# Weighting V for heads 1 to 3 on GpSimd in place of VectorE in a two-layer graph attention kernel

### What is the reference?

```python
def _L1_gnn_ref(x, adj, W, a, gamma, beta):
    h = (x @ W).reshape(N, H, D)                       # H = 4, D = 32
    si = jnp.einsum('nhd,d->nh', h, a[:D, 0])
    sj = jnp.einsum('nhd,d->nh', h, a[D:, 0])
    e = si[:, :, None] + sj.T[None, :, :]
    e = jnp.where(e > 0, e, 0.2 * e)
    e = jnp.where(adj[:, None, :] > 0, e, -9e15)
    attn = jax.nn.softmax(e, axis=-1)
    out = jnp.einsum('nhm,mhd->nhd', attn, h).reshape(N, H * D)
    ...
    return gamma * (out - mu) * jax.lax.rsqrt(var + LN_EPS) + beta
...
h = jnp.maximum(_layernorm(x), 0.0); x = x + _L0_gnn_ref(h, adj, ...)
h = jnp.maximum(_layernorm(x), 0.0); x = x + _L1_gnn_ref(h, adj, ...)
```

### What was edited?

GpSimd gets a `v_weighted` of its own for heads 1 to 3, with the same waits, behind its work of the first layer; the calls of VectorE's `v_weighted` in the loop over heads are left out. Head 0 stays on VectorE.

```diff
             for t in range(T - 2, T):
                 add_to_sum(t)
 
+            def v_weighted(h, b):
+
+                t = b * VB
+                pool.wait_ge(group_done, h * (HALVES * GROUPS) + (2 * b + 2 - GROUPS))
+                pool.wait_ge(v_ready, h * VBATCHES + (b - 1))
+                for k in range(2):
+                    ins = pool.tensor_tensor(work[:, b % 2, k], hfeat[:, t:t + VB, h, :],
+                                             bd[:, t:t + VB, k, h:h + 1].to_broadcast([P, VB, HW]), ALU.mult)
+                ins.then_inc(v_f32, 1)
+
+            pool.wait_ge(bd_ready, 1)
+            for h in range(1, H):
+                for b in range(VBATCHES):
+                    v_weighted(h, b)
+
...
             with dve.Fori(0, H - 1) as h:
-                unit(h, 1, early_hooks(h, 1), v_hooks(h + 1, [(3, v_weighted, 0), (5, v_remainder, 0), (5, v_weighted, 1), (7, v_low, 0),
-                                                              (7, v_remainder, 1), (7, v_weighted, 2)]))
-                unit(h + 1, 0, early_hooks(h + 1, 0), v_hooks(h + 1, [(1, v_low, 1), (1, v_remainder, 2), (1, v_weighted, 3), (3, v_low, 2),
+                unit(h, 1, early_hooks(h, 1), v_hooks(h + 1, [(5, v_remainder, 0), (7, v_low, 0),
+                                                              (7, v_remainder, 1)]))
+                unit(h + 1, 0, early_hooks(h + 1, 0), v_hooks(h + 1, [(1, v_low, 1), (1, v_remainder, 2), (3, v_low, 2),
                                                                       (3, v_remainder, 3), (5, v_low, 3)]))
```

### Where does the old version spend its time?

One profiled execution on the slowest core, in us unless ns is written; L12 is line 12 of the kernel. 1 busy time (PEld: TensorE's weight loads), 2 busy tenths in 40 slices (PEclk: granted clock), 3 DMA queues, 4 the chain that ended last, 5 costly groups with the idle time before them and its releaser, 6 DMA issues.

```text
span 659.7 us, 22103 instructions
## 1 busy us (share of the span) xinstructions
PE 580.4 (88%) x9440; PEld 500.6 (76%) x9440; DVE 591.8 (90%) x1027; ACT 471.7 (72%) x502; POOL 58.9 (9%) x107
## 2 busy tenths in 40 slices
PE   1769999999959949999988999988999988999940
PEld 1736666666636629999988999988989988999940
DVE  5898988888858568899999999999989999999997
ACT  3452222222214669999999999999999999999743
POOL 0001333322223330000000000000000000000000
PEclk9999999999989978999999999999999999999985
DMA  8992799999994003020020030020040030030004
GB/s 285 376 408 113 261 413 409 411 411 409 411 331 171 13 15 66 3 67 3 3 67 2 3 67 3 2 67 3 2 67 3 3 66 3 3 115 3 2 2 144
DMA packets 44121, 85.83 MB, mean 130 GB/s; under 512 B 3456, under 2 KB 25088, under 8 KB 44032
## 3 DMA queue, kind: packets, MB, share of 16 engines
q1 hardware_dynamic: 38704, 82.13, 34.9%
q10 hardware_dynamic: 5328, 2.36, 1.3%
HBM read 80.22 MB, written 4.26 MB: 128 GB/s over the span
## 4 chain that ended last, share of the span: by engine, by line
PE 42%; DVE 28%; DMA 14%; issue 12%; DVEq 3%; ACT 0%; ACTq 0%
PE ps L634 28%; DMA arena<-in_adj 13%; PE ps L581 12%; DVE arena L799 6%; DVE arena L809 6%; DVE arena L963 2%; DVE mask L687 2%; DMA mask<-in_b_fc 1%; DVE arena L926 1%; DVE arena L942 1%; DVE arena L905 1%; DVE stats L1013 1%; DVEq L1033 1%; PE ps L551 1%; DVE arena L914 1%
## 5 line engine op out<-in xcount | busy, mean ns | idle before, releaser
L634 PE MATMUL ps<-arena 128*128 128x99 bf16 x8192 | 371.4, 208 | 17.3 <-DVE arena L809 9.3
L634 PEld LDWEIGHTS ps<-arena 128*128 128x128 fp8e4 x8192 | 368.3, 97 | 20.5 <-issue 20.1
L394 ACT ACTIVATE arena<-arena,sj 128x2048 int8<-128x2048 f32 x192 | 366.8, 1990 | 4.3 <-PE ps L634 4.2
L581 PE MATMUL ps<-arena,mask 128*128 128x388 bf16 x1024 | 179.6, 329 | 5.4 <-DVE arena L780 2.8
L581 PEld LDWEIGHTS ps<-arena,mask 128*128 128x128 fp8e4 x1024 | 99.8, 98 | 70.0 <-issue 7.9
L809 DVE SCALAR_TENSOR_TENSOR arena<-arena,mask 128x2048 uint32<-128x2048 uint32 x64 | 146.2, 2285 | 4.0 <-ACT arena L394 4.0
L687 DVE TENSOR_SCALAR mask<-arena 128x1024 int8<-128x1024 int32 x108 | 76.5, 711 | 17.5 <-DMA arena<-in_adj 16.8
L963 DVE TENSOR_SCALAR arena<-arena 128x2048 uint32<-128x2048 uint32 x64 | 78.1, 1221 | 2.1 <-PE ps L634 2.1
L405 ACT ACTIVATE arena<-arena,mv 128x128 f32<-128x128 f32 x32 | 12.9, 402 | 92.3 <-DVE mv L833 92.2
L799 DVE TENSOR_SCALAR arena<-arena 128x2048 int8<-128x2048 f32 x62 | 78.7, 1270 | 0.0
L926 DVE TENSOR_REDUCE arena<-ps 128x132 f32<-128x396 f32 x64 | 34.1, 566 | 3.6 <-PE ps L634 1.0
(11 more groups left out here) (116 smaller groups left out, 339.4 us busy)
## 6 DMA issues: line engine op xcount, KB each, us to landing
arena<-in_adj SPq DMA_DIRECT2D x108, 512.0 KB, 9.6
mask<-in_adj SPq DMA_DIRECT2D x5, 2048.0 KB, 22.1
arena<-si_rows SPq DMA_DIRECT2D x8, 1024.0 KB, 9.2
hfeat<-in_x SPq DMA_DIRECT2D x4, 512.0 KB, 5.8
x_rows<-arena ACTq DMA_DIRECT2D x32, 64.0 KB, 5.6
arena<-x_rows SPq DMA_DIRECT2D x5, 256.0 KB, 5.4
out_rows<-arena SPq DMA_DIRECT2D x5, 256.0 KB, 2.0
late<-x_rows SPq DMA_DIRECT2D x3, 256.0 KB, 3.4
```

The costliest lines, as they stand in the source:

```text
L394: act.activation(slots[g % SLOTS][:, :, j, :].bitcast(I8), sib[c].rearrange("p (t i) -> p t i", t=HT), ACT.Sign, bias=bias).then_inc(signs, 1)
L581: ins = pe.matmul(acc[s][:, 0:G_COLS], mask[:, t, j, :].bitcast(FP8), G[:, j, :], start=(j == 0), stop=(j == T - 1))
L634: ins = pe.matmul(ps[:, BANKS * k + b, at:at + 3 * HW], slots[g % SLOTS][:, i, j, :].bitcast(FP8), V[:, g * GT + j, k, :], start=(g == 0 a ...
```

### How fast was the old version?

| what | us |
|---|---|
| time, median of 3 runs (range) | 664.06 (663.27 to 665.32) |
| the profiled execution: its time | 661.57 |
| the profiled execution: its span | 659.7 |
| TensorE busy, matmuls | 580.4 |
| VectorE busy | 591.8 |
| ScalarE busy | 471.7 |
| GpSimd busy | 58.9 |

### What did the forecast say?

VectorE was taken as tightest, ScalarE some 4 us and TensorE some 10 behind. Of 8.3 us freed, contention returns up to 4, likely half; net some 6, about 4 reaching the end: 660.0 us, 655.5 to 671 at 8 in 10.

### Did it help?

Run time went up by 1.3%.

With the change the kernel takes 673.58 us (median of 5 runs, 670.24 to 674.57) against 664.06 us before (median of 5 runs, 663.27 to 665.32): a ratio of 1.0134, with a 95% interval of 1.0107 to 1.0162. It became slower by about 9.5 us. The profiled execution of after took 670.24 us; its span is 668.4 us, 8.7 us more than that of before (659.7).

What follows compares the result with a forecast made beforehand.

Steps and rivals of the forecast that it cites:

- VectorE is rid of 8.3 us: Second layer's loop over heads: twelve pairs of products leave VectorE, 0.69 us each, 8.3 us in all.
- Of that some 4 us can reach the end, since ScalarE and TensorE are close behind: Loop over heads: 4 to 6 us of the 8.3 can be had; about 4 of net 6 reach the end.
- the slack that this step counted on: ScalarE's signs in the loop over heads wait 4.3 us for matmuls, plus its small lead over VectorE.
- A pair comes out 1 us later than on VectorE; ScalarE's conversion behind it has that much room, I think.: Loop over heads: each GpSimd pair is 1 us later than on VectorE, and ScalarE's conversion can absorb that.
- The estimate of 0.84 us for one product: GpSimd, loop over heads: a product of 264 elements takes about 0.84 us, 20 us for all 24.
- GpSimd's accesses cost VectorE at most 4 us, likely 2.: Loop over heads: 20 us of GpSimd work take back up to 4 us of VectorE's gain, likely half of it.
- The bound: From first-layer comparisons: at most 77 ns lost each, 8.3 us over 108, beside 37 us of GpSimd work; at most a fifth.
- The way to the other side: Whole-instruction exclusion: VectorE loses 20 us, gains 8.3, kernel ends near 676 us; no own chance, slower overall 0.30.

### Why was the prediction wrong?

660.0 us was forecast, 655.5 to 671; 673.58 us was measured, against 664.06 before. The main cause: where VectorE runs without a gap, GpSimd's products wait far longer than they work, so the two products of batch 0 take 10.85 us in place of 0.77 on VectorE. ScalarE, which rounds them next, had 3.25 us of room. It stands still for 13.6 us over three heads, and being as full as VectorE, it hands that on: the signs come late, the mask passes wait for signs (13.7 us in place of 4.0), and TensorE waits 21.2 us in place of 17.3 and runs its matmuls more slowly besides (376.3 us busy in place of 371.4). With the products started earlier and nothing else changed, the kernel took 663.29 us against 663.65 before; with nothing moved to GpSimd, and VectorE's own products of batch 0 made late enough to hold ScalarE up for 13.8 us, it took 673.48 us. So the lateness is shown to be the cause of the loss. That it is VectorE which keeps GpSimd waiting was read from the timelines: in the kernel with the early start a pair that fell into a gap of VectorE took 1.25 us, and one beside a VectorE without a gap 9.54.

Point by point:

- **VectorE is rid of 8.3 us.** Right: the products' busy time fell by 9.3 us, of which neighbours overlap a part.
- **Of that some 4 us can reach the end, since ScalarE and TensorE are close behind.** Right, as far as VectorE is really spared: with the products on GpSimd cut to 8 of 264 elements and started early, the kernel took 659.44 us against 664.23. ScalarE's signs then waited 0.5 us for matmuls in all, in place of 4.3, so the slack that this step counted on was used up.
- **"A pair comes out 1 us later than on VectorE; ScalarE's conversion behind it has that much room, I think."** This is the step that failed, and by itself it made the loss: without the lateness the kernel was as fast as before. The room was there, 3.25 us, and could have been read; the size of the delay was wrong. The pair took 10.1 us longer than on VectorE (10.85 in place of 0.77), not 1. The estimate of 0.84 us for one product was worked out from GpSimd's means in the first layer, where VectorE is less full. Those means were themselves mixed: in the trace of before the product of 4 elements that averages 500 ns took 195 ns at least and 648 at the median, and an addition of 132 elements 460 ns at least and 2392 at most. Such a spread on instructions of one size was a sign of waiting, and beside a VectorE with no idle time it grew: 636 ns at least, 5705 at most.
- **GpSimd's accesses cost VectorE at most 4 us, likely 2.** Undersized. They cost 6.3 us in the change and 5.4 with the early start. The bound was taken from the comparisons of the first layer, whose mean hardly moved; by the spread above it was likely GpSimd that waited there. This term cost the gain but made no loss: with the early start and 5.4 us of it, the kernel was as fast as before.
- **The way to the other side: GpSimd and VectorE shut each other out, VectorE loses 20 us, 676 us.** Its time came close to 673.58 by luck, for the mechanism isn't the one at work: VectorE lost 6.3 us, not 20. Shutting out happened, but it was mostly GpSimd that was shut out, and the price was paid on a third engine.

The sum on ScalarE nearly closes. Its waits for products rose by 13.6 us, its waits for matmuls ahead of signs fell from 4.3 to 0.5, since it was now itself the later one: 9.8 us net, beside the 8.7 us by which the spans of the two profiled executions differ.

### What carries over to other kernels?

Before work moves from a full VectorE to an idle GpSimd, look at when the consumer wants the result: an idle engine can still be a slow one beside the engine that it is to relieve (here 10.85 us for a pair of products that takes 1.25 in a gap of VectorE), and the delay then lands on whoever waits. Start such work as early as its buffers allow (here a wait that guarded another buffer held it back), and count on GpSimd's accesses giving part of the freed time back: here 5.4 of 9.3 us. A wide spread between the durations of an instruction of one size points to waiting, as it did here, and a mean that holds it is no price.

### What did the runs show of the hardware?

GpSimd waited far beyond one VectorE instruction. In the kernel with the change, its first product of the pair at 410.91 ended at about 416.06, while VectorE issued a sign, a negative pass, a mask pass and a small product back to back; it came through when VectorE had reached a short operation, which took 0.64 us in place of 0.17. How long it waited there had nothing to do with its size: with the products started early, a pair took 8.68 us with 8 elements each and 9.54 us with 264, at the same place of the program, and 0.39 and 1.25 us in a gap of VectorE. Both are 8.29 us of waiting. The two timelines around the gap, of the kernel with the early start and products in full size:

```profile
266.08 1.25 POOL L347 TENSOR_TENSOR arena<-hfeat,late 128x264 f32<-128x264 f32 x2 [24.20 <-DVE arena L928]
```

```profile
265.24 0.70 DVE L928 TENSOR_TENSOR arena<-arena 128x528 bf16<-128x528 f32 x1
267.36 2.29 DVE L823 SCALAR_TENSOR_TENSOR arena<-arena,mask 128x2048 uint32<-128x2048 uint32 x1 [1.42 <-ACT arena L408]
```

Why it was let in just there, at the short operation, and not between the long instructions is open.

Reductions of VectorE out of TensorE's accumulator memory didn't shut GpSimd out. In the kernel with the change the pair at 439.21 took 1.58 us, 0.33 more than in the gap above, and a subtraction of VectorE was still running when it began; the four reductions that follow took 1.99 us, as long as in the trace of before. The timeline of VectorE, after:

```profile
438.99 0.70 DVE L925 TENSOR_TENSOR arena<-arena 128x528 f32<-128x528 f32 x1
439.61 1.99 DVE L941 TENSOR_REDUCE arena<-ps 128x132 f32<-128x396 f32 x4
```

The Trainium skill, in "SBUF — State Buffer", section "Who interferes with whom", says that VectorE and GpSimd share a pair of ports of the on-chip memory as an exclusive lock, held for a whole instruction, that VectorE instructions with two inputs in that memory or in a two-port mode contend for it, and that a reduction never does. The traces agree in two points: single VectorE instructions grew by about 0.45 us, and the pair beside the reductions took 1.58 us. They don't show GpSimd's wait ending with one instruction, though: the wait above outlasted four.

The waits also moved TensorE's granted clock. The windows of before and then of after, for one head (span; PE, PEld, DVE, ACT and POOL busy; clock, DMA share, GB/s):

```profile
396.00:494.00 98.00, 92.41 (x2047) 91.41 (x2045) 96.08 (x97) 95.92 (x57) 0.00 (x0) 1.00 0.13 24
```

```profile
396.00:494.00 98.00, 92.06 (x2011) 91.09 (x2009) 94.26 (x88) 93.47 (x56) 18.91 (x8) 0.98 0.11 23
```

It fell from 1.00 to 0.98 on average over the head, and that is one short stretch at half the clock. After ScalarE's stop the matmuls wait 2.64 us for a mask pass, and when they begin again the granted clock is 0.50, the level of 1.2 GHz in place of 2.4, for some 3 us. TensorE's timeline, and its windows (us; busy; clock, DMA share, GB/s), after:

```profile
430.59 5.61 PE L649 MATMUL ps<-arena 128*128 128x99 bf16 x93 [2.64 <-DVE arena L824]
```

```profile
430.50:431.00 0.50, 0.41 (x6) 0.50 0.00 0
...
432.50:433.00 0.50, 0.50 (x9) 0.50 0.00 0
433.00:433.50 0.50, 0.50 (x10) 0.57 0.00 0
433.50:434.00 0.50, 0.50 (x15) 1.00 0.00 0
```

This comes once for each of the three heads, and not at all from 300 to 592 us of the trace of before, where the matmuls' longest wait was 1.85 us. The 8192 matmuls of the second layer were busy for 376.3 us in place of 371.4 and waited 21.2 us in place of 17.3; the two rises add up to 8.8 us, beside 8.7 us of span. The kernel with late products on VectorE shows the same 0.98 and 376.7 us, and the one with products on GpSimd started early 1.00 and 371.9 us, so it follows the waits and not GpSimd. By these sums about half of the loss (4.9 of 8.8 us, an estimate) is matmuls that ran more slowly; no run changed the clock by itself.
